# The clears between GpSimd's scatters in the attention stage: 320 scratch columns in place of 176

**Profiler page.** How to read it: one execution, slowest core, us unless ns; L and a number is a source line. 1 busy time by engine, 2 the same in 40 slices (tenths; PEclk the granted TensorE clock), 3 DMA queues, 4 the chain that set the end, 5 groups by cost and what they waited for, 6 DMA issues and landing times.

```text
span 1078.9 us, 19270 instructions
## 1 busy us (share of the span) xinstructions
PE 805.4 (75%) x4480; PEld 653.4 (61%) x4481; DVE 705.0 (65%) x2510; ACT 573.3 (53%) x1588; POOL 730.4 (68%) x1127
## 2 busy tenths in 40 slices
PE   3698788886419999999855677565740599999991
PEld 2576677766408999998622344332430499998880
DVE  5688888875524545554578998999852145665675
ACT  2786677662204333335569898898730243433430
POOL 3008777886755888887800377887787288888784
PEclk9788777776559999999887887887865699999996
DMA  6023321322255666666312332231124366889885
GB/s 200 20 60 92 97 60 61 93 77 74 79 136 165 181 184 186 185 184 208 102 58 78 96 108 80 85 95 52 52 65 121 100 185 186 246 279 289 268 249 154
DMA packets 160255, 142.69 MB, mean 132 GB/s; under 512 B 17817, under 2 KB 133154, under 8 KB 160070
## 3 DMA queue, kind: packets, MB, share of 16 engines
q1 hardware_dynamic: 121744, 70.98, 23.9%
q10 hardware_dynamic: 20854, 37.24, 11.1%
q0 software_dynamic: 17600, 33.87, 9.2%
HBM read 93.47 MB, written 50.37 MB: 133 GB/s over the span
## 4 chain that ended last, share of the span: by engine, by line
PE 45%; ACT 19%; DVE 11%; POOL 10%; issue 9%; DMA 4%; ACTq 1%; DVEq 0%; SPq 0%; POOLq 0%; another core or an unknown queue 0%
PE banks L1055 18%; PE banks L1075 9%; POOL queue_dram L567 6%; PE banks L927 4%; ACT qkv L737 3%; PE banks L953 2%; PE banks L1063 2%; POOL result_dram L580 2%; PE banks L960 2%; ACT hmix L636 2%; PE banks L1110 2%; POOL spacer L542 2%; ACT out_squares L665 2%; DVE hffn L1255 2%; PE banks L1111 1%
## 5 line engine op out<-in xcount | busy, mean ns | idle before, releaser
L580 POOL DMA_INDIRECT result_dram<-ytile,result_row x284 | 279.2, 983 | 94.7 <-issue 39.0
L567 POOL DMA_INDIRECT queue_dram<-hffn,place_i x256 | 300.3, 1173 | 60.5 <-issue 44.7
L1055 PE MATMUL banks<-xt,tile_up 128*128 128x256 f32 x1136 | 272.5, 383 | 4.3 <-DVE gated L1403 4.3
L746 ACT ACTIVATE gated<-banks,tile_bias 128x256 f32<-128x256 f32 x284 | 119.0, 470 | 234.2 <-PE banks L1055 210.2
L1403 DVE SCALAR_TENSOR_TENSOR gated<-banks,tile_bias,gated 128x256 f32<-128x256 f32 x284 | 124.2, 479 | 160.3 <-ACT gated L746 159.9
L1055 PEld LDWEIGHTS banks<-xt,tile_up 128*128 128x128 f32 x1136 | 207.6, 193 | 27.9 <-issue 3.4
L1075 PE MATMUL banks<-wdown_sb,gated 128*128 x1136 | 150.7, 276 | 3.8 <-DVE ytile L1411 2.0
L1075 PEld LDWEIGHTS banks<-wdown_sb,gated 128*128 128x128 f32 x1136 | 138.9, 193 | 4.4 <-issue 4.2
L542 POOL MEMSET spacer<- 128x176 f32 x508 | 132.9, 262 | 0.3
L557 POOL COPY hffn<-top_f 128x4 f32<-128x4 f32 x32 | 5.0, 190 | 170.9 <-DVE place_i L1301 170.9
L1063 PE MATMUL banks<-k_sb,xtile 128*128 128x128 f32 x284 | 55.7, 279 | 61.2 <-DMA xtile<-queue_dram 61.2
(11 more groups left out here) (203 smaller groups left out, 1564.2 us busy)
## 6 DMA issues: line engine op xcount, KB each, us to landing
tile_up<-w_up ACTq DMA_DIRECT2D x142, 256.0 KB
xtile<-queue_dram SPq DMA_DIRECT2D x142, 130.0 KB
qkv<-result_dram SPq DMA_DIRECT2D x24, 512.0 KB
x_dram<-xres SPq DMA_DIRECT2D x32, 256.0 KB, 3.4
result_dram<-ytile,result_row POOLq DMA_INDIRECT x284
xin<-x SPq DMA_DIRECT2D x16, 256.0 KB, 5.0
xold<-x SPq DMA_DIRECT2D x16, 256.0 KB, 4.0
queue_dram<-hffn,place_i POOLq DMA_INDIRECT x256, 2.4
```

Source lines behind the costliest of these rows:

```text
L567: nc.gpsimd.indirect_dma_start(queue_dram, bass.IndirectOffsetOnAxis(ap=place_i[s][:, at:at + 1], axis=0), hffn[s][c][:, j, :], None).then ...
L580: nc.gpsimd.indirect_dma_start(result_dram, bass.IndirectOffsetOnAxis(ap=result_row[i % SLOTS][:, h:h + 1], axis=0), ytile[i % SLOTS][:, h ...
L746: last = nc.scalar.activation(gated[i % GSLOTS][:, h, :], ps_up[i % 2][:, h, :], ACT.Silu, bias=tile_bias[i % STEP][:, h:h + 1])
L1055: last = nc.tensor.matmul(ps_up[i % 2][:, h, :], tile_up[i % WSLOTS][:, h * P:(h + 1) * P], xt[i % 2][:], start=True, stop=True)
```

**Timings so far.**

- median of 3 runs: 1079.98 us (1078.81 to 1081.55)
- the profiled execution: time, span: 1080.85 us, 1078.9 us
- TensorE busy: 805.4 us (75%)
- GpSimd busy: 730.4 us (68%)
- VectorE busy: 705.0 us (65%)
- ScalarE busy: 573.3 us (53%)
- mean granted TensorE clock: 0.835 of full speed

**Task.**

```python
x = x + attention(layernorm(x))        # linear attention, 16 heads of 8, rmsnorm on q, k and the output
x = x + experts(layernorm(x))          # 8 experts, the top 2 of each token, gated by a softmax
x = x + time_mixing(layernorm(x))      # a scan over tokens (wkv), per channel
x = x + experts(layernorm(x))          # the same experts and weights again

# experts
scores = x @ Wr.T + br
idx = top_k(scores + biases, 2)
h = x @ Wl1[e] + bl1[e]                # 128 -> 2 x 256
y = (silu(h[:256]) * h[256:]) @ Wl2[e] + bl2[e]
out = sum over the 2 chosen experts of weight * y
```

**Modification.** In the attention stage each clear behind a scatter covers 320 of the scratch tile's columns; the time-mixing stage and the expert stages keep 176. The tile grows to 8 slots of 320 columns. Besides, the semaphore `numbered` and GpSimd's wait on it are gone from `scatter`, and the three semaphores of the bias moves at the start became one that counts.

```diff
-SPACERS, SPACER_W = 8, 176
+SPACERS, SPACER_W, SPACER_A = 8, 176, 320
...
-        spacer = sb("spacer", [P, SPACERS, SPACER_W])
+        spacer = sb("spacer", [P, SPACERS, SPACER_A])
...
-        bias_in, split_out, rows_in = sem("bias_in"), sem("split_out"), sem("rows_in")
+        bias_moved = sem("bias_moved")
...
-            def space(at, count):
+            def space(at, count, width=SPACER_W):
...
-                clear = nc.gpsimd.memset(spacer[:, slot, :], 0.0)
+                clear = nc.gpsimd.memset(spacer[:, slot, 0:width], 0.0)
...
-                    last = nc.gpsimd.tensor_copy(hffn[s][c][:, :, D], k_sb[:, bass.ds(at + (K_TOKEN + c * TPC), TPC)])
-                last.then_inc(numbered, 1)
+                    nc.gpsimd.tensor_copy(hffn[s][c][:, :, D], k_sb[:, bass.ds(at + (K_TOKEN + c * TPC), TPC)])
...
-                pool.wait_ge(numbered, m)
-                pool.sem_inc(place_taken, 1)
                 pool.wait_ge(marked, m + 1)
                 pool.sem_inc(place_taken, 1)
...
-                                space(at, BT * TOPK)
+                                space(at, BT * TOPK, SPACER_A if f == FIRST else SPACER_W)
```

More of the change, by code:

```diff
@@ L295, in program @@
             sem("seen_ready"), sem("count_ready"), sem("tail_ready"), sem("tails_queued"))
-        spaced, numbered, marked = sem("spaced"), sem("numbered"), sem("marked")
+        spaced, marked = sem("spaced"), sem("marked")
         started_ready, ends_ready, past_ready, entries_ready = sem("started_ready"), sem("ends_ready"), sem("past_ready"), sem("entries_ready")
@@ L382, in _ @@
         def _(sp):
-            sp.dma_start(bias_sb[:], bias_cols).then_inc(bias_in, 16)
+            sp.dma_start(bias_sb[:], bias_cols).then_inc(bias_moved, 16)
             for c in range(HALVES):
@@ L891, in _ @@
             act.wait_ge(split_done, 1)
-            nc.scalar.dma_start(split_dram.rearrange("i (p n) -> p i n", p=P), bias_parts[:]).then_inc(split_out, 16)
-            act.wait_ge(split_out, 16)
+            nc.scalar.dma_start(split_dram.rearrange("i (p n) -> p i n", p=P), bias_parts[:]).then_inc(bias_moved, 16)
+            act.wait_ge(bias_moved, 2 * 16)
             act.wait_ge(split_done, 2)
-            nc.scalar.dma_start(bias_rows[0:3, :], split_dram).then_inc(rows_in, 16)
+            nc.scalar.dma_start(bias_rows[0:3, :], split_dram).then_inc(bias_moved, 16)
             attention(None, None, 1)
@@ L1158, in _ @@
             pe.wait_ge(setup_done, 1)
-            pe.wait_ge(rows_in, 16)
+            pe.wait_ge(bias_moved, 3 * 16)
             project_qkv(1, range(BT))
@@ L1210, in settle @@
                 need(mark(ins))
-            dve.wait_ge(bias_in, 16)
+            dve.wait_ge(bias_moved, 16)
             settle(nc.vector.tensor_copy(bias_parts[:, 0, :], bias_sb[:]))
```

**Estimate beforehand.** Up to about 293 us the prediction took TensorE, ScalarE and VectorE, not GpSimd, to bound the kernel. Extra clearing adding nothing, 1080 less 0.2 us led to 1079.9 us forecast, between 1077.3 and 1083.0 us.

**After the run.** The edit hardly moved the run time (+0.39%).

| | before | after |
|---|---|---|
| median of 36 runs each | 1080.16 us (1076.91 to 1086.28) | 1084.9 us (1079.81 to 1089.01) |
| ratio of the times | | 1.0039, 95% interval 1.0029 to 1.005 |
| profiled execution: time, span | 1080.85, 1078.9 us | 1081.88, 1080.0 us |
| GpSimd busy | 730.4 us | 738.9 us |
| VectorE busy | 705.0 us | 711.4 us |

The kernel became slower by 0.39%, about 4.2 us (1080.16 x 0.0039); the two medians as they stand differ by 4.7 us. The profiled execution after the change is one of the quicker ones of its kernel (1081.88 us beside a median of 1084.9), so this trace shows only 1.1 us of the loss. A second trace of the changed kernel comes with the experiments.

What follows compares the result with a forecast made beforehand.

Steps and rivals of the forecast that it cites:

- The step that failed: Attention stage: about 11 us of extra GpSimd clearing over seven batches fits into its waits for VectorE; nothing reaches the end.
- The sum: Whole kernel: extra clearing adds nothing at the end, the removed wait saves a little; 1080 less 0.2 us.
- The size of a clear: GpSimd, attention stage: each widened clear was expected to take about 100 ns more, 1.6 us a batch.
- The line through a 4-column copy and the clear: GpSimd: 190 ns for 4 columns, 262 ns for 176 give 0.4 ns a column, 60 ns for 144 more.
- The strongest way to slower: Batch 7's later scatters: two lasting 2.51 us make GpSimd 2.2 to 4.0 us late, at worst 1084.0 us; slower 0.13.
- the removed wait and the joined semaphores: The wait on `numbered` saves perhaps 0.1 us before each routing stage's last scatters; joined start semaphores order nothing new.
- The saving of 0.2 us: Whole kernel: the amount taken off 1080 us in the forecast, under what the runs differ by among themselves.

**Why the prediction was wrong.**

- The main cause of the outcome: GpSimd's clears hold up the instructions with which VectorE normalises rows, TENSOR_SCALARs that read one tile and two scalars for each partition, and wider clears do so longer. The 96 of them between 80 and 320 us went from a mean of 369 ns (expert input) and 372 ns (attention input) to 492 and 477 ns. That is 4.1 us of VectorE's busy time, in which overlapping neighbours count once, and 4.9 us in a second trace. Those of the expert input lie on the chain from each batch's attention output to its routing. The width of the clears alone, put into the kernel before, gave 1.0043 of its time (1.0027 to 1.006). With the normalising rewritten to read two tiles, the whole change left the time where it was: 1.0002 (0.9984 to 1.002) of before, against 1.0039 (1.0029 to 1.005) without that.
- The step that failed is that the extra clearing costs only GpSimd's time, which fits into its waits, so that nothing of it reaches the end (1080 less 0.2 us). Its first half held: after the change GpSimd still waited for VectorE before every batch, at the least 0.5 us. The second half didn't follow, because here GpSimd's clears cost VectorE time while GpSimd had time to spare. The sum had no term for it. That the 4 us aren't GpSimd's own time is shown by the kernel with two-input normalising, whose clears were as wide and as long. A kernel whose GpSimd spent as long on clears (43.3 us) with only one column more per scatter took 1.0011 of before (0.9992 to 1.0031), which agrees but could still hide a part of the loss.
- The size of a clear was judged nearly right: 100 ns more each was expected, 119 ns was measured (383 against 264), so 1.9 us a batch in place of 1.6. The line through a 4-column copy and the clear, which gave 0.4 ns a column and 60 ns for 144 columns, was too flat: the two clears differ by 0.83 ns a column (119 / 144). A clear of a single column took 121 ns in another kernel, less than the copy's 190 ns.
- The strongest way to slower that was named, two long scatters in batch 7 that make GpSimd 2.2 to 4.0 us late, was another mechanism, and its 1084.0 us lay near the outcome by chance. In the changed kernel the scatters were shorter on average, not longer (1105 ns in place of 1136 between 80 and 320 us), and GpSimd didn't come late. How little was left of its margin shows with the two-input normalising: there GpSimd went on to batch 8 without a wait, 0.2 us late at most, and the kernel's time couldn't be told from before's.
- That the removed wait and the joined semaphores change next to nothing held: with everything but the width the kernel took 1.0008 of before (0.9992 to 1.0023). The saving of 0.2 us is too small for these runs to show.
- The Trainium skill, "SBUF — State Buffer", section "SBUF: two separate sides", says that VectorE and GpSimd share a port pair as an exclusive lock, which VectorE needs in a two-port mode and, with two SBUF inputs, only against a GpSimd operation that reads SBUF. The traces agree in which instructions are held up: a clear has no input tile, and with wider clears the 128x512 TENSOR_TENSOR stayed at 683 ns while the TENSOR_SCALARs grew. The Trainium skill's "VectorE: DVE Perf Modes", section "Mode 2×_2P — use both read ports for one tensor", names float32 `tensor_scalar` as a user of that mode; no run here shows the mode itself, and the two-input form (346 ns) took hardly longer than an undisturbed TENSOR_SCALAR (333 ns).
- What stays open: whether all of the 4.2 us arise in the attention stage. From batch 1's places to batch 8's the three traces with wide clears and one-input normalising took 211.0, 213.7 and 213.9 us; the three with clears of at most 176 columns and that form took 209.9, 211.5 and 209.7 us. The means differ by 2.5 us, which leaves 1.7. But the whole spans of the same traces differ by only 2.1 us on average (1082.5 against 1080.5), so these traces may show no rest at all, and three of each are too few to place one. Nor is it settled how a clear holds up the other engine; the last section has what the traces show of that.

**What to carry to other kernels.**

Before filler work is put on an engine that waits, ask whether it can hold up the engines on the chain. Here GpSimd had at least 2.1 us to spare before each batch, and its wider clears still cost 4 us, because VectorE's one-input instructions waited for them. Compare the shortest and the median duration of an instruction: here the shortest stayed at 333 ns and the median grew from 346 to 460, the sign of a wait inside it. Where such waits lie on the chain, try a form with two tile inputs. Here that form cost nothing by itself (0.9998 of before, 0.9978 to 1.0017) and took the sensitivity away.

**What the runs showed of the hardware that was not expected.**

- The longest waits don't fall into the time in which the trace puts the clear. The longest normalising TENSOR_SCALAR of the expert input grew by 247 ns (575 to 822), while one clear grew by 119 ns. It lay 489 ns above the undisturbed 333 ns, more than a whole clear of 383 ns. The 822 ns one of the changed kernel starts at 131.92 us and ends 0.02 us after the start of a clear; until then GpSimd has a scatter in the trace:

```profile
L1252 DVE TENSOR_SCALAR hffn<-xres,moment,rstd x2: 631/726/822, 131.9 to 132.2; 128x128 f32<-128x128 f32 x2
```

```profile
131.74 0.97 POOL L564 DMA_INDIRECT queue_dram<-hffn,place_i  x1 [0.17 <-issue]
132.72 0.39 POOL L542 MEMSET spacer<- 128x320 f32 x1
```

- The long ones are tied to the clears all the same. In this trace 51 of the 96 last over 400 ns, and every one of them ends 23 to 34, 90 to 101 or 463 to 482 ns after the start of a clear. In the two other traces with wide clears and this form it is the same within 5 ns. Whether the clear begins earlier than the trace says, or holds the TENSOR_SCALAR back before it begins, is not settled.
- The normalising time reacts far from evenly to the clear's width. In the traces with 176 columns the means lie 33 to 45 ns above the 333 ns, in those with 320 columns 142 to 177 ns: about four times as much for 1.8 times the columns.
- A second clear of a single column (121 ns) next to one of 176 columns left the TENSOR_SCALARs nearly alone (372 and 378 ns), although GpSimd was clearing for as long in all.
- Float32 SCALAR_TENSOR_TENSORs of 128 columns took 346 and 343 ns, no longer than the one-input TENSOR_SCALARs with narrow clears beside them (369 and 372 ns).
- The scatters averaged 1105 to 1110 ns between 80 and 320 us in the three traces with wide clears and one-input normalising, and 1136 to 1155 ns in the five others, the one with wide clears and two-input normalising among them (1144 ns). Why is not settled.
